# Every fourth channel per state tile: a strided source for the spread transfers, with relaid instruction orders

**Trace summary.** How to read it: one execution, slowest core, us unless ns; L and a number is a source line. 1 busy time by engine, 2 the same in 40 slices (tenths; PEclk the granted TensorE clock), 3 DMA queues, 4 the chain that set the end, 5 groups by cost and what they waited for, 6 DMA issues and landing times.

```text
span 849.9 us, 11261 instructions; the slowest of 8 cores (838.1 to 849.9 us)
## 1 busy us (share of the span) xinstructions
...
## 2 busy tenths in 40 slices
...
GB/s 222 133 1 1 77 71 202 62 72 152 81 95 72 122 178 58 47 180 153 48 41 57 128 101 141 135 89 92 0 112 131 129 58 144 141 76 1 20 20 39
...
## 3 DMA queue, kind: packets, MB, share of 16 engines
q1 hardware_dynamic: 29708, 77.50, 36.7%
...
...
## 4 chain that ended last, share of the span: by engine, by line
PE 32%; DVE 28%; issue 18%; DMA 11%; ACT 10%; SPq 2%; DVEq 0%; ACTq 0%
DVE hb L1571 12%; PE ps L906 8%; PE ps L928 7%; DMA dx_t<-dx 6%; DVE hb L1587 5%; PE ps L871 4%; DVE hb L1553 4%; DMA b_t<-scr 3%; PE ps L842 2%; PE ps L884 2%; ACT da L1293 2%; DVE ys L1452 2%; PE ps L1025 2%; ACT da L1288 2%; PE ps L962 1%
## 5 line engine op out<-in xcount | busy, mean ns | idle before, releaser
L1571 DVE TENSOR_TENSOR_SCAN hb<-da,hb 128x1570 f32<-128x1570 f32 (+2 forms) x88 | 286.0, 3275 | 5.1 <-ACT da L1288 3.5
L928 PEld LDWEIGHTS ps<-down_k,ys 121*128 121x128 f32 x1152 | 141.8, 197 | 29.4 <-DVE ys L1452 11.5
L928 PE MATMUL ps<-down_k,ys 121*128 121x66 f32 (+2 forms) x1152 | 145.9, 280 | 15.0 <-DVE ys L1452 12.4
L906 PE MATMUL ps<-xt,up_k 123*121 123x256 f32 (+2 forms) x512 | 149.8, 434 | 10.3 <-ACT ys L1202 5.5
L842 PE MATMUL ps<-pad,conv_w 128*128 128x392 f32 x432 | 151.2, 497 | 1.1 <-ACT pad L1182 1.1
L1293 ACT ACTIVATE da<-dx_t,a_neg 128x784 f32<-128x784 f32 x128 | 114.0, 942 | 49.0 <-DVE hb L1571 30.2
L1587 DVE TENSOR_TENSOR hb<-hb,c_t 128x3136 f32<-128x3136 f32 (+1 forms) x48 | 143.5, 3008 | 0.2
L1202 ACT ACTIVATE ys<-ps 121x512 f32<-121x512 f32 x144 | 84.0, 593 | 79.9 <-PE ps L906 61.8
L1553 DVE TENSOR_TENSOR hb<-dx_t,b_t 128x3136 f32<-128x3136 f32 x32 | 109.0, 3418 | 13.2 <-PE ps L1025 5.0
L842 PEld LDWEIGHTS ps<-pad,conv_w 128*128 128x128 f32 x432 | 80.7, 190 | 61.3 <-issue 5.2
L906 PEld LDWEIGHTS ps<-xt,up_k 123*121 123x121 f32 x512 | 83.8, 192 | 54.1 <-ACT ys L1202 23.5
...
...
## 6 DMA issues: line engine op xcount, KB each, us to landing
dx_t<-dx SPq DMA_DIRECT2D x32, 784.0 KB, 12.4
...
xb<-xs SPq DMA_DIRECT2D x3, 784.0 KB, 4.5
...
```

What stands on the lines that cost most here:

```text
L906: mm = nc.tensor.matmul(out[0:KP, at:at + len(tiles) * P], up_k[1 - p][0:KP + 2, 4 * a + b, :], x16[0:KP + 2, pa[0]:pa[-1] + 1:2, pb[0]:pb ...
L928: mm = nc.tensor.matmul(img(ps[:, reg, 0:17 * WW])[:, h + h0:h + h1, w + w0:w + w1], ys[0:KP, y % NY, at + n * P:at + (n + 1) * P], down_k ...
L1571: nc.vector.tensor_tensor_scan(h, a, b, 0.0, ALU.mult, ALU.add).then_inc(scan_done, 1)
```

**Timings so far.**

| | before |
|---|---|
| time, median of 3 runs | 849.33 us (848.66 to 898.7) |
| profiled execution: its time / its span | 851.72 us / 849.9 us |
| spans of the 8 cores | 838.1 to 849.9 us |
| busy: PE / DVE / ACT | 86% / 85% / 64% |
| queue of the transfers, share of 16 engines | 36.7% |
| chain that ended last | PE 32%, DVE 28%, issue 18%, DMA 11%, ACT 10% |
| of it, DMA dx_t<-dx / DMA b_t<-scr | 6% / 3% |

**Task.**

```python
# x: [32, 256, 28, 28] float32; _gn is a group norm over 32 groups
x = x + _L0_conv_ref(_gn(x), ...)   # masked 3x3 convolution
x = x + _L1_conv_ref(_gn(x), ...)   # 2x up-filter, leaky ReLU, clamp, 2x down-filter
x = x + _L2_conv_ref(_gn(x), ...)   # three-level state-space branch, below
x = x + _L3_conv_ref(_gn(x), ...)   # as L1

# inside L2, for 128 inner channels, at 49, 196 and twice at 784 positions:
delta = softplus(einsum('blr,dr->bld', dts, dtw) + dtb)
dA  = exp(delta[..., None] * A)                      # 16 states per channel
dBx = delta[..., None] * Bs[:, :, None, :] * xt[..., None]
h = h * da + dbx;  y = einsum('bdn,bn->bd', h, c)    # along the positions
y = y + xt * Dv;   y = layernorm(y) * g + be         # over the channels
out = out1 * silu(z);  out = conv1x1(out, out_w, out_b)
```

**Modification.**

`spread` reads the partitions `i, i+4, i+8, ...` instead of 32 neighbours. State tile j therefore holds every fourth channel, and the scan's output comes out of TensorE in that channel order; the constants that meet it there (`in_z`, `in_b`, `out_w`, `ln_g`, `ln_b`, `al`, `dvd`) are permuted on the host to match. Shapes, bytes and the number of instructions of the transfers stay. All four order lists are written anew, with the same entries: some 170 lines, of which the first lines for two engines are shown.

```diff
-sp.dma_start(dx_t[:, j, at:at + 2 * n], dx[32 * i:32 * i + 32, 0:2 * n].unsqueeze(1).broadcast_to([32, 4, 2 * n])).then_inc(dx_in[j], 16)
+sp.dma_start(dx_t[:, j, at:at + 2 * n], dx[i:P:4, 0:2 * n].unsqueeze(1).broadcast_to([32, 4, 2 * n])).then_inc(dx_in[j], 16)
...
-a["in_z"] = L2["in_w"][P:].reshape(P, NC, P).transpose(2, 1, 0)
-a["in_b"] = cols(L2["in_b"])
+grouped = np.arange(P).reshape(32, 4).T.reshape(P)
+a["in_z"] = L2["in_w"][P:][grouped].reshape(P, NC, P).transpose(2, 1, 0)
+a["in_b"] = np.stack([L2["in_b"][:P], L2["in_b"][P:][grouped]], 1)
...
-a["out_w"] = L2["out_w"].T
+a["out_w"] = L2["out_w"].T[grouped]
...
+if name != "dt_b":
+    a[name] = a[name][grouped]
...
-a["al"] = al.reshape(3, 4, 32, 4, 4).transpose(2, 4, 0, 3, 1).reshape(P, 3, 16)
-a["dvd"] = np.stack([np.diag(L2[f"Dv{i}"]) for i in (1, 2, 3)], 1)
+a["al"] = al.reshape(3, 32, 4, 4, 4).transpose(1, 4, 0, 3, 2).reshape(P, 3, 16)
+a["dvd"] = np.stack([np.diag(L2[f"Dv{i}"])[:, grouped] for i in (1, 2, 3)], 1)
...
 SP_ORDER = """
-load.1@1 load.0@1 spill@0 load.0@2 load.1@2 sx.0.2@0 bcw.0@0 bl.0@0 sx.1.3@0 bcw.1@0 cl.0@0 bl.1@0 cl.1@0 bcw.2@0
+load.0@1 load.1@1 sx.0.2@0 bcw.0@0 bl.0@0 sx.1.3@0 bcw.1@0 cl.0@0 bl.1@0 spill@0 load.1@2 cl.1@0 sx.2.3@0 sx.2.1@0
...
 DVE_ORDER = """
-wv.1@0 ww.1@0 wu.0@0 ww.0@0 wu.1@0 wa.0@0 wb.0@0 wa.1@0 wa.2@0 wb.1@0 wb.2@0 kron.0@0 kron.1@0 wa.3@0 wb.3@0
+wv.1@0 ww.1@0 ww.0@0 wu.0@0 wu.1@0 kron.0@0 wa.0@0 wb.0@0 wa.1@0 wa.2@0 wb.1@0 wb.2@0 kron.1@0 kron.2@0 wa.3@0 wb.3@0
```

More of the change, by code:

```diff
@@ L119 @@
 SP_ORDER = """
-load.1@1 load.0@1 spill@0 load.0@2 load.1@2 sx.0.2@0 bcw.0@0 bl.0@0 sx.1.3@0 bcw.1@0 cl.0@0 bl.1@0 cl.1@0 bcw.2@0
[L121 to L129, removed]
+load.0@1 load.1@1 sx.0.2@0 bcw.0@0 bl.0@0 sx.1.3@0 bcw.1@0 cl.0@0 bl.1@0 spill@0 load.1@2 cl.1@0 sx.2.3@0 sx.2.1@0
+bcw.2@0 bl.3@0 sx.2.2@0 sx.2.0@0 cl.2@0 bl.2@0 bl.4@0 cl.4@0 cl.3@0 bl.5@0 load.0@2 sx.3.1@0 cl.5@0 sx.3.3@0 sx.3.0@0
+sx.3.2@0 bl.6@0 cl.7@0 bl.7@0 cl.6@0 cl.8@0 bl.8@0 spill@1 back@0 bl.9@0 bcw.0@1 bcw.1@1 bl.0@1 cl.9@0 sx.0.2@1 cl.0@1
+sx.1.3@1 bl.1@1 bcw.2@1 bl.3@1 cl.1@1 bl.2@1 sx.2.3@1 sx.2.0@1 sx.2.2@1 sx.2.1@1 bl.4@1 cl.2@1 cl.4@1 cl.3@1 cl.5@1
+bl.6@1 bl.5@1 bl.7@1 sx.3.2@1 sx.3.0@1 sx.3.1@1 sx.3.3@1 cl.6@1 cl.7@1 spill@2 load.0@3 load.1@3 bl.8@1 cl.8@1 bl.9@1
+bcw.0@2 cl.9@1 bcw.1@2 bcw.2@2 sx.0.2@2 cl.0@2 bl.0@2 sx.1.3@2 cl.2@2 bl.1@2 sx.2.3@2 cl.1@2 bl.2@2 sx.2.2@2 bl.3@2
+sx.2.0@2 sx.2.1@2 store.0@0 cl.3@2 store.1@0 back@1 bl.4@2 bl.5@2 cl.4@2 cl.5@2 bl.6@2 sx.3.1@2 sx.3.0@2 sx.3.2@2
+bl.7@2 sx.3.3@2 cl.7@2 bl.9@2 cl.6@2 bl.8@2 cl.8@2 cl.9@2 bcw.0@3 sx.0.2@3 cl.0@3 bl.0@3 sx.1.3@3 bcw.1@3 bl.1@3
+sx.2.3@3 cl.1@3 sx.2.2@3 bcw.2@3 bl.3@3 bl.2@3 cl.2@3 sx.2.1@3 sx.2.0@3 bl.4@3 cl.3@3 cl.5@3 bl.5@3 cl.4@3 sx.3.1@3
+bl.7@3 store.0@1 sx.3.0@3 sx.3.3@3 bl.6@3 sx.3.2@3 store.1@1 back@2 cl.7@3 cl.6@3 cl.8@3 bl.9@3 bl.8@3 cl.9@3
 store.0@2 store.1@2 store.0@3 store.1@3
@@ L134 @@
 gm1.0.0@0 gm2.0.0@0 gm1.0.1@0 gm2.0.1@0 wc.0.0@0 wc.2.0@0 wc.1.0@0 wc.0.1@0 wc.1.1@0 wc.2.1@0 wc.0.2@0 wc.0.3@0
[L135 to L183, removed]
@@ L184 @@
-cen.2@3 var.2@3 yi.3@3 bo.0@2 gm1.1.0@2 gm2.1.0@2 bo.1@2 turn.0.0.0@2 turn.0.0.1@2 turn.0.0.2@2 turn.0.0.3@2 red.8@3
-gm1.1.1@2 up.0.0.0@2 up.0.0.1@2 up.0.0.2@2 up.0.0.3@2 up.0.0.4@2 gm2.1.1@2 down.0.0.0@2 down.0.0.1@2 red.9@3
-turn.0.1.0@2 turn.0.1.1@2 down.0.0.2@2 down.0.0.3@2 turn.0.1.2@2 turn.0.1.3@2 down.0.0.4@2 up.0.0.5@2 up.0.0.6@2
-up.0.0.7@2 up.0.0.8@2 down.0.0.5@2 down.0.0.6@2 down.0.0.7@2 down.0.0.8@2 up.0.1.0@2 up.0.1.1@2 up.0.1.2@2 up.0.1.3@2
-up.0.1.4@2 red.10@3 red.11@3 down.0.1.0@2 cen.3@3 down.0.1.1@2 up.0.1.5@2 var.3@3 down.0.1.2@2 up.0.1.6@2 up.0.1.7@2
@@ L194 @@
-up.0.1.7@3 down.0.1.3@3 down.0.1.4@3 down.0.1.5@3 up.0.1.8@3 down.0.1.6@3 down.0.1.7@3 down.0.1.8@3
+wc.1.2@0 wc.1.3@0 wc.2.2@0 wc.2.3@0 gm1.2.0@0 wc.3.0@0 gm2.2.0@0 comb@0 gm1.0.1@1 wc.3.2@0 turn.1.0.0@0 turn.1.0.1@0
+wc.3.1@0 turn.1.0.2@0 turn.1.0.3@0 wc.3.3@0 up.1.0.0@0 up.1.0.1@0 up.1.0.2@0 down.1.0.0@0 gm1.2.1@0 up.1.0.3@0
+up.1.0.4@0 down.1.0.1@0 down.1.0.2@0 up.1.0.5@0 up.1.0.6@0 down.1.0.3@0 gm2.2.1@0 up.1.0.7@0 up.1.0.8@0 down.1.0.4@0
+down.1.0.5@0 turn.1.1.0@0 turn.1.1.1@0 down.1.0.6@0 turn.1.1.2@0 turn.1.1.3@0 down.1.0.7@0 gm1.0.0@1 up.1.1.0@0
@@ new lines @@
+up.1.1.1@0 down.1.0.8@0 up.1.1.2@0 up.1.1.3@0 down.1.1.0@0 up.1.1.4@0 up.1.1.5@0 down.1.1.1@0 gm2.0.0@1 down.1.1.2@0
+up.1.1.6@0 up.1.1.7@0 up.1.1.8@0 down.1.1.3@0 down.1.1.4@0 gm2.0.1@1 down.1.1.5@0 down.1.1.6@0 down.1.1.7@0
+down.1.1.8@0 gm1.3.0@0 gm2.3.0@0 gm1.3.1@0 gm2.3.1@0 f1@0 f2@0 f3@0 v.0@0 yi.0@0 conv.0.0@1 v.1@0 conv.0.1@1 bc.0@0
+bc.1@0 conv.0.2@1 conv.0.3@1 v.2@0 conv.0.4@1 bc.2@0 red.0@0 red.1@0 conv.0.5@1 z@0 conv.1.0@1 conv.1.1@1 conv.1.2@1
+cen.0@0 conv.1.3@1 conv.1.4@1 conv.1.5@1 yi.1@0 var.0@0 gm1.2.0@1 conv.2.0@1 gm2.2.0@1 red.2@0 red.3@0 turn.1.0.0@1
@@ new lines @@
+turn.1.0.1@1 turn.1.0.2@1 turn.1.0.3@1 conv.2.1@1 cen.1@0 up.1.0.0@1 up.1.0.1@1 var.1@0 yi.2@0 up.1.0.2@1 up.1.0.3@1
+v.3@0 conv.2.2@1 conv.2.3@1 red.4@0 conv.3.0@1 conv.3.1@1 conv.3.2@1 conv.3.3@1 conv.3.4@1 conv.2.4@1 conv.2.5@1
+conv.3.5@1 gm1.0.0@2 gm1.0.1@2 red.5@0 gm1.2.1@1 gm2.0.0@2 down.1.0.0@1 down.1.0.1@1 up.1.0.4@1 up.1.0.5@1 up.1.0.6@1
+down.1.0.2@1 gm2.2.1@1 down.1.0.3@1 down.1.0.4@1 up.1.0.7@1 up.1.0.8@1 down.1.0.5@1 turn.1.1.0@1 turn.1.1.1@1
+turn.1.1.2@1 turn.1.1.3@1 down.1.0.6@1 down.1.0.7@1 down.1.0.8@1 gm2.0.1@2 red.6@0 up.1.1.0@1 up.1.1.1@1 up.1.1.2@1
@@ new lines @@
+up.1.1.3@1 up.1.1.4@1 red.7@0 down.1.1.0@1 down.1.1.1@1 up.1.1.5@1 up.1.1.6@1 gm1.3.0@1 down.1.1.2@1 down.1.1.3@1
+down.1.1.4@1 down.1.1.5@1 up.1.1.7@1 up.1.1.8@1 down.1.1.6@1 yi.3@0 down.1.1.7@1 down.1.1.8@1 gm2.3.0@1 cen.2@0
+red.8@0 conv.0.0@2 var.2@0 gm1.3.1@1 conv.0.1@2 gm2.3.1@1 conv.0.2@2 f1@1 f2@1 f3@1 bc.0@1 red.9@0 bc.1@1 v.0@1
+conv.0.3@2 conv.0.4@2 conv.0.5@2 v.1@1 red.10@0 v.2@1 conv.1.0@2 conv.1.1@2 conv.1.2@2 red.11@0 conv.1.3@2 cen.3@0
+conv.1.4@2 var.3@0 yi.0@1 red.0@1 red.1@1 yi.1@1 bc.2@1 conv.1.5@2 cen.0@1 var.0@1 conv.2.0@2 gm1.2.0@2 bo.0@0
@@ new lines @@
+conv.2.1@2 bo.1@0 conv.2.2@2 z@1 conv.2.3@2 gm2.2.0@2 red.2@1 conv.2.4@2 red.3@1 turn.1.0.0@2 turn.1.0.1@2 conv.2.5@2
+turn.1.0.2@2 turn.1.0.3@2 yi.2@1 up.1.0.0@2 up.1.0.1@2 up.1.0.2@2 up.1.0.3@2 gm1.1.0@0 cen.1@1 conv.3.0@2 conv.3.1@2
+var.1@1 red.4@1 conv.3.2@2 conv.3.3@2 conv.3.4@2 conv.3.5@2 v.3@1 gm1.1.1@0 gm1.2.1@2 down.1.0.0@2 down.1.0.1@2
+up.1.0.4@2 up.1.0.5@2 down.1.0.2@2 up.1.0.6@2 gm2.2.1@2 down.1.0.3@2 up.1.0.7@2 down.1.0.4@2 up.1.0.8@2 red.5@1
+turn.1.1.0@2 turn.1.1.1@2 down.1.0.5@2 turn.1.1.2@2 turn.1.1.3@2 down.1.0.6@2 down.1.0.7@2 up.1.1.0@2 up.1.1.1@2
@@ new lines @@
+up.1.1.2@2 down.1.0.8@2 up.1.1.3@2 up.1.1.4@2 up.1.1.5@2 down.1.1.0@2 down.1.1.1@2 down.1.1.2@2 down.1.1.3@2
+up.1.1.6@2 up.1.1.7@2 up.1.1.8@2 down.1.1.4@2 gm1.3.0@2 down.1.1.5@2 down.1.1.6@2 down.1.1.7@2 down.1.1.8@2 gm2.3.0@2
+red.6@1 red.7@1 gm1.3.1@2 gm2.3.1@2 cen.2@1 var.2@1 z@2 yi.3@1 gm1.0.0@3 f1@2 gm1.0.1@3 gm2.0.0@3 f2@2 red.8@1
+gm2.1.1@0 gm2.1.0@0 f3@2 bc.0@2 bc.1@2 turn.0.0.0@0 turn.0.0.1@0 red.9@1 turn.0.0.2@0 turn.0.0.3@0 bc.2@2 turn.0.1.0@0
+turn.0.1.1@0 up.0.0.0@0 up.0.0.1@0 up.0.0.2@0 v.0@2 up.0.0.3@0 red.10@1 down.0.0.0@0 gm2.0.1@3 up.0.0.4@0 down.0.0.1@0
@@ new lines @@
+up.0.0.5@0 v.1@2 turn.0.1.2@0 turn.0.1.3@0 down.0.0.2@0 up.0.0.6@0 up.0.0.7@0 down.0.0.3@0 down.0.0.4@0 up.0.0.8@0
+up.0.1.0@0 down.0.0.5@0 down.0.0.6@0 down.0.0.7@0 down.0.0.8@0 up.0.1.1@0 red.11@1 up.0.1.2@0 down.0.1.0@0 up.0.1.3@0
+up.0.1.4@0 cen.3@1 down.0.1.1@0 down.0.1.2@0 up.0.1.5@0 up.0.1.6@0 v.2@2 up.0.1.7@0 down.0.1.3@0 var.3@1 up.0.1.8@0
+down.0.1.4@0 down.0.1.5@0 down.0.1.6@0 down.0.1.7@0 down.0.1.8@0 yi.0@2 red.0@2 red.1@2 conv.0.0@3 yi.1@2 conv.0.1@3
+conv.0.2@3 conv.0.3@3 conv.0.4@3 conv.0.5@3 conv.1.0@3 cen.0@2 red.2@2 conv.1.1@3 conv.1.2@3 var.0@2 red.3@2
@@ new lines @@
+conv.1.3@3 conv.1.4@3 conv.1.5@3 conv.2.0@3 yi.2@2 gm1.2.0@3 conv.2.1@3 gm2.2.0@3 conv.2.2@3 conv.2.3@3 turn.1.0.0@3
+turn.1.0.1@3 conv.2.4@3 turn.1.0.2@3 turn.1.0.3@3 red.4@2 up.1.0.0@3 up.1.0.1@3 up.1.0.2@3 up.1.0.3@3 cen.1@2 red.5@2
+var.1@2 conv.3.0@3 v.3@2 conv.2.5@3 up.1.0.4@3 bo.0@1 conv.3.1@3 conv.3.2@3 conv.3.3@3 conv.3.4@3 conv.3.5@3
+up.1.0.5@3 down.1.0.0@3 red.6@2 up.1.0.6@3 down.1.0.1@3 red.7@2 down.1.0.2@3 gm1.2.1@3 down.1.0.3@3 down.1.0.4@3
+gm2.2.1@3 up.1.0.7@3 up.1.0.8@3 bo.1@1 turn.1.1.0@3 turn.1.1.1@3 down.1.0.5@3 turn.1.1.2@3 turn.1.1.3@3 down.1.0.6@3
@@ new lines @@
+down.1.0.7@3 yi.3@2 up.1.1.0@3 down.1.0.8@3 up.1.1.1@3 up.1.1.2@3 up.1.1.3@3 up.1.1.4@3 down.1.1.0@3 down.1.1.1@3
+up.1.1.5@3 up.1.1.6@3 cen.2@2 down.1.1.2@3 down.1.1.3@3 down.1.1.4@3 up.1.1.7@3 up.1.1.8@3 red.8@2 down.1.1.5@3
+gm1.3.0@3 down.1.1.6@3 down.1.1.7@3 down.1.1.8@3 gm2.3.0@3 var.2@2 red.9@2 gm1.3.1@3 gm2.3.1@3 gm1.1.0@1 f1@3 f2@3
+f3@3 gm1.1.1@1 v.0@3 bc.0@3 bc.1@3 v.1@3 red.10@2 red.11@2 v.2@3 yi.0@3 red.0@3 red.1@3 cen.3@2 bc.2@3 yi.1@3 cen.0@3
+var.3@2 var.0@3 z@3 gm2.1.1@1 red.2@3 gm2.1.0@1 red.3@3 turn.0.0.0@1 turn.0.0.1@1 cen.1@3 turn.0.0.2@1 turn.0.0.3@1
@@ new lines @@
```

(41 more changed lines are left out.)

148 lines of the change are left out of this document (80 added, 68 removed).

**After the run.** Run time went down by 1.5%.

The kernel after takes 0.985 times the time of the one before, 95% interval 0.982 to 0.988: 836.84 and 835.41 us, against a median of 849.04 us. Timed once more on another occasion, it took a median of 838.18 us, ratio 0.986, interval 0.983 to 0.989. So 12 to 13 us are gone, 1.4 to 1.5%.

The account below looks back on a forecast made before the run. The prediction took VectorE to bound the kernel between 110 and 770 us; 7 us of waits coming back and 1 us for the relaid orders gave 849 - 8 = 841 us, with a range of 828 to 851 us.

Parts of the forecast that it names:

- the long middle stretch: Between 110 and 770 us: bound by VectorE, busy 623.6 of 660 us, so at most 36.4 us to win.
- Its condition: In the 32 large transfers: if 32 neighbouring source partitions hold reads back, spreading them brings the slow start to the later rate.
- the later part of a spread: Four large transfers together: 127 GB/s in the first 5 us, 218 GB/s later, the rate the start should reach.
- four transfers to end 2 to 5 us earlier: Spread of four transfers, 3.2 MB in 15 to 17 us: ends some 2 to 5 us earlier at the later rate.
- VectorE's direct waits for a spread: Between 110 and 770 us: VectorE idle 4.8 us directly for a spread transfer, part of the 14.8 us.
- its waits for ScalarE's `dx`: VectorE idle 10.0 us for ScalarE's `dx`, which itself had waited 11.8 us for the last transfer out of that tile.
- half of the 14.8 us: Of VectorE's waits for spreads and ScalarE's `dx`, a half taken to come back: 7 us.
- 1 us of gain: Relaid orders may win or lose a few microseconds elsewhere; counted as 1 us gained.
- that case: Strongest way to the other side: no faster read, relaid orders delay a transfer or reduction; VectorE idle 10 us more, 859 us.

**Why the prediction was right in its main line, and where it was not.**

**The main cause.** The gain comes from the stride in the source of the spread transfers, the copies by DMA of `dx` into the state tiles `dx_t`; no share of the relaid order lists in the time is shown. With the stride put into the kernel before and its order lists kept, the kernel took 837.84 us, beside 838.18 us for the whole change in the same comparison, both 0.986 times the time of before (0.983 to 0.989). With the relaid lists but 32 neighbouring partitions it took 907.33 us, 1.068 times. On core 0 the large transfers landed 12.4 us after their issue before and 6.7 us after, and VectorE's idle time from 110 us to the last gate (the last step of the last sample's scans) fell from 40.8 to 22.2 us, with 649 and 647 us of work in it.

**Right: what bounds the kernel, and what holds the transfers back.** The prediction had the long middle stretch bound by VectorE, with no less work to do, so that only idle time could be won. On core 0 its busy time to the last gate lies between 647 and 649 us in every kernel that was run, and the idle time alone ranges from 22 to 90 us. Its condition, that 32 neighbouring source partitions hold the reads back, held: with nothing but the stride and its constants changed, the large transfers landed after 5.2 instead of 12.4 us.

**Wrong in size: how much faster a transfer gets.** The prediction took the rate of the later part of a spread, 218 GB/s, for what the reads would come to, and four transfers to end 2 to 5 us earlier. Measured, a full stretch runs at 373 to 439 GB/s, and the median transfer alone lands 5.7 us earlier. The 218 GB/s were no ceiling of the copy: they were measured on a spread that read neighbours.

The Trainium skill's page SBUF — State Buffer, section Door 1: The DMA port swizzle (why `[64,N]` ≈ `[32,N]`), says that the rate of DMA depends on how many of 16 ports the partitions reach, that partitions 0 to 63 reach the same eight as 0 to 31, and all 128 reach sixteen. On the main step the trace is in line with that: with the source rows in one half, every second partition, spreads ran at 201 to 232 GB/s, and with every fourth, in both halves, at 373 to 439, though the two differ in spacing too. By ports alone 32 neighbours and every second of 64 partitions would be alike; here they landed after 12.3 and 9.5 us in the median, and the measurement decides: the spacing of the rows, or something that goes with it, counts too.

**Wrong in place: which waits come back.** The prediction summed 4.8 us of VectorE's direct waits for a spread and 10.0 us of its waits for ScalarE's `dx`, which it led back to the spreads, and took half of the 14.8 us, with no row for the half. The direct waits vanished altogether, and so did 3.4 us of waits for `b_t`, whose loads stand behind the spreads in the same queue; these were left out of the sum. The 10.0 us did not move (11.4 us after, and 8.2 and 9.6 us in two profiles of the stride alone), and read one by one more than half of it never led to a spread. Of the three waits before, two, of 3.73 and 1.76 us, were for the first `dx` of a sample, ahead of which ScalarE had waited for TensorE and not for a transfer. Only in the third was ScalarE held by transfers; VectorE's wait and ScalarE's, before:

```profile
116.18 0.36 DVE L1526 TENSOR_TENSOR dx<-dx,f 128x196 f32<-128x196 f32 x1 [4.56 <-ACT dx L1249]
```

```profile
115.73 0.42 ACT L1249 ACTIVATE dx<-ps,dt_b 128x196 f32<-128x196 f32 x1 [4.34 <-DMA dx_t<-dx]
```

It waited for four small transfers of 49 KB, which SyncE takes 2.54 us to issue and which landed 2.0 us after their issue before and 1.9 us after. ScalarE's wait for them was still 4.22 us in the kernel after: the higher rate of the large transfers did nothing here.

On core 0 the direct waits and those for `b_t` make 8.2 us of the 18.6 us of idle time that went; the rest lies in small waits of VectorE for ScalarE and TensorE. Over all eight cores, with the stride alone, the mean idle time fell from 35.7 us to 26.9 and 25.8 us in its two profiles; of that, direct waits for a spread made 2.3 us, those for `b_t` 1.4 us, and waits for a reduction by TensorE 2.3 and 3.4 us. By what path faster transfers shorten that last kind, the runs do not show.

**Not shown: a gain of the relaid orders.** They were counted with 1 us of gain. Beside the stride they add nothing that the runs can show (838.18 against 837.84 us): over the eight cores VectorE was idle for 21.5 us to the last gate with the new lists and 25.8 us with the old, and the way from there to the end took 53.8 and 50.4 us. And they are no free choice: with the slow transfers they cost 60 us (907.33 against 847.57 us in that comparison), where the prediction had priced that case, no faster read and a transfer put later by the lists, at 10 us. The first loss shows how: a load of `b_t` that waits for a write stands between the two halves of a set of spreads, so that the second half was issued at 150.2 instead of 141.1 us and VectorE stood idle for 12.66 us at that one place. The fast reads closed this way.

The forecast of 841 us came 3 to 6 us above what was measured, and that it came so near is in part luck. Half of a sum was taken of which one term came back whole and the other not at all, and the waits for `b_t`, TensorE and ScalarE that also went were not in it.
